# A new order of the four engines' work in a mixer step of a one-layer MetaFormer

## The diff under test

The list of every engine is put in another order. TensorE mixes the first half of the channels, transposes the next image's rows and then mixes the second half. ScalarE repeats the last 64 channels of `xn` (GpSimd did), copies the transposed next rows ahead of all its scaled pieces, copies `x2t` and the attended rows after five of its ten pieces instead of after seven, and takes the first norm's deviation at the end of the step before instead of in the step itself. VectorE takes the first statistics before the second norm, normalises ahead of `split_o`, maps the keys behind `split_x_low`, and does the low part of two weight splits out of four (one before); GpSimd does two (three before).

```diff
--- before.py
+++ after.py
@@ -588,17 +588,10 @@
                     ins = pool.tensor_scalar(vx[:, :, i, :], vs[:, :, :], piece[:, i:i + 1], 1.0, ALU.mult, ALU.mult)
                 ins.then_inc(vx_pool, 1)
 
-            def repeat_last(rows, ready, done, s, k):
-
-                reach_alone(pool, pool_passed, (ready, s.n(k + 1)))
-                copy_on(pool, rows[:, :, C:CX], rows[:, :, P:C]).then_inc(done, 1)
-
             def step_a(s):
-                if batches(s, 1):
-                    repeat_last(xn, xn_ok, xn_twice, s, 1)
                 if batches(s, 0):
                     scale_v(s, 0)
-                if parts(s, 0) and s.slot(0, U) != 2:
+                if parts(s, 0) and s.slot(0, U) < 2:
                     split_low(pool, pool_passed, s, 0)
                 if batches(s, -4) and not counts_late(s):
                     count_rows(pool, pool_passed, s, -4)
@@ -840,19 +833,18 @@
                 if s.number() == 0:
                     dve.wait_ge(small_in, 16 * 10)
 
-                for k, stage in ((-3, moments2), (-3, invert2), (-3, normalise2), (-5, store_gap),
-                                 (1, statistics), (-2, split_o),
-                                 (1, moments), (0, q_map), (1, invert), (-4, add_bias), (-5, add_region), (1, normalise),
+                for k, stage in ((-3, moments2), (1, statistics), (1, moments), (-3, invert2), (-3, normalise2), (-5, store_gap),
+                                 (0, q_map), (1, invert), (1, normalise), (-2, split_o), (-4, add_bias), (-5, add_region),
                                  (-4, largest), (-5, own_ranks), (-1, lambda s, k: own_heads(s, k, 0)), (-4, experts),
-                                 (-5, sum_places), (0, k_map), (-1, lambda s, k: own_heads(s, k, 1)),
-                                 (1, split_x_low), (-4, one_hot),
+                                 (-5, sum_places), (-1, lambda s, k: own_heads(s, k, 1)),
+                                 (1, split_x_low), (0, k_map), (-4, one_hot),
                                  (-2, residual), (-2, statistics2)):
                     if batches(s, k):
                         stage(s, k)
                     if stage is split_o:
                         for part in shared_parts(s, dve):
                             split_low(dve, dve_passed, part, 0)
-                    if stage is residual and parts(s, 0) and s.slot(0, U) == 2:
+                    if stage is residual and parts(s, 0) and s.slot(0, U) >= 2:
 
                         split_low(dve, dve_passed, s, 0)
                     if stage is one_hot and batches(s, -4) and counts_late(s):
@@ -973,6 +965,12 @@
                 reach(act, q_ps_ok, s.n(k))
                 act.activation(xh[:, :, :], xt[:, :, :], ACT.Copy).then_inc(xh_ok, 1)
 
+            def spread1(s, k):
+
+                reach(act, mv_ok, s.n(k + 1))
+                reach(act, rstd_ok, s.n(k))
+                act.activation(std1[:, :], mv[:, s.slot(k, 2), :, 1], ACT.Sqrt, scale=1.0 + EPS_LN, bias=eps[:, 0:1]).then_inc(std_ok, 1)
+
             def scale_v(s, first, last):
                 for i in range(first, last):
                     ins = act.activation(vx[:, :, i, :], vs[:, :, :], ACT.Copy, scale=piece[:, i:i + 1])
@@ -989,6 +987,19 @@
                 else:
                     reach_alone(act, act_passed, (raw_in, s.linear(16 * 7, 16 * arrived)))
                 act.activation(high, src, ACT.Copy).then_inc(high_ok, 1)
+
+            def copy_attended(s, k):
+                reach(act, orow_ok, s.n(k + 1))
+                reach(act, xt_ps_ok, at_most(s.n(k + 2 + 1), BATCH))
+                attended = orow_ps.rearrange("p (j c) -> p j c", j=J)
+                act.activation(o_rows[:, :, 0:C], attended, ACT.Copy)
+                act.activation(o_rows[:, :, C:CX], attended[:, :, P:C], ACT.Copy).then_inc(orow_copied, 1)
+
+            def copy_x2t(s, k):
+                reach(act, x2_ps_ok, s.n(k + 1))
+                reach(act, xl_ok, at_most(s.n(k + 4 + 1), BATCH))
+                act.activation(x2t[:, 0, :], xt_ps[:, 0, :], ACT.Copy)
+                act.activation(x2t[0:CB, 1, :], xt_ps[0:CB, 1, :], ACT.Copy).then_inc(x2t_ok, 1)
 
             def step_a(s):
                 if batches(s, -2):
@@ -1004,44 +1015,39 @@
                     for j in range(J):
                         ins = act.activation(vs[:, j, :], kv_ps[j][:, C:2 * C], ACT.Copy)
                     ins.then_inc(v_ok, 1)
-                if batches(s, 1):
-                    reach(act, mv_ok, s.n(1 + 1))
-                    reach(act, rstd_ok, s.n(1))
-                    act.activation(std1[:, :], mv[:, s.slot(1, 2), :, 1], ACT.Sqrt, scale=1.0 + EPS_LN, bias=eps[:, 0:1]).then_inc(std_ok, 1)
+                if batches(s, 1) and s.number() is not None and s.number() < 0:
+                    spread1(s, 1)
                 if parts(s, 0):
                     split_part(s, 0)
                 for part in shared_parts(s, act):
                     split_part(part, 0)
+                if batches(s, 1):
+                    reach(act, xn_ok, s.n(1 + 1))
+                    act.activation(xn[:, :, C:CX], xn[:, :, P:C], ACT.Copy).then_inc(xn_twice, 1)
+                    copy_xt(s, 1)
+                    split_x_high(s, 1)
                 if batches(s, 0):
                     reach(act, v_ok, s.n(0 + 1))
                     reach(act, mix_ok[1], s.n(0))
                     if s.number() == 0:
                         act.wait_ge(dve_made, DVE_CONSTANTS)
-                    scale_v(s, VX_POOL, VX_POOL + 1)
-                if batches(s, 1):
-                    copy_xt(s, 1)
-                    split_x_high(s, 1)
+                    scale_v(s, VX_POOL, VX_POOL + 5)
+                if batches(s, -3):
+                    copy_x2t(s, -3)
+                if batches(s, -1):
+                    copy_attended(s, -1)
                 if batches(s, 0):
-                    scale_v(s, VX_POOL + 1, PIECES - 3)
-                if batches(s, -1):
-                    reach(act, orow_ok, s.n(-1 + 1))
-                    reach(act, xt_ps_ok, at_most(s.n(1 + 1), BATCH))
-                    attended = orow_ps.rearrange("p (j c) -> p j c", j=J)
-                    act.activation(o_rows[:, :, 0:C], attended, ACT.Copy)
-                    act.activation(o_rows[:, :, C:CX], attended[:, :, P:C], ACT.Copy).then_inc(orow_copied, 1)
-                if batches(s, -3):
-                    reach(act, x2_ps_ok, s.n(-3 + 1))
-                    reach(act, xl_ok, at_most(s.n(1 + 1), BATCH))
-                    act.activation(x2t[:, 0, :], xt_ps[:, 0, :], ACT.Copy)
-                    act.activation(x2t[0:CB, 1, :], xt_ps[0:CB, 1, :], ACT.Copy).then_inc(x2t_ok, 1)
-                if batches(s, 0):
-                    scale_v(s, PIECES - 3, PIECES - 2)
+                    scale_v(s, VX_POOL + 5, VX_POOL + 7)
                 if batches(s, -2):
                     reach(act, mv2_ok, s.n(-2 + 1))
                     reach(act, rstd2_ok, s.n(-2))
                     act.activation(std2[:, :], mv2[:, :, 1], ACT.Sqrt, bias=eps[:, 1:2]).then_inc(std2_ok, 1)
                 if batches(s, 0):
-                    scale_v(s, PIECES - 2, PIECES)
+                    scale_v(s, VX_POOL + 7, VX_POOL + 8)
+                if batches(s, 2):
+                    spread1(s, 2)
+                if batches(s, 0):
+                    scale_v(s, VX_POOL + 8, PIECES)
 
             a_steps(act, step_a)
             act.wait_ge(gap_ok, BATCH)
@@ -1105,20 +1111,18 @@
                         (qb[:, c], xh[:, 1, :]), (qb[:, c], xl[:, 1, :])])
                 ins.then_inc(q_ps_ok, 1)
 
-            def mix_kv(s, k):
+            def mix_kv(s, k, h):
 
                 reach(pe, k_ok, s.n(k + 1))
-                for h in range(2):
-                    reach(pe, kvbd_ok[h], s.n(k))
+                reach(pe, kvbd_ok[h], s.n(k))
                 reach(pe, vx_pool, s.n(k + 1))
                 reach(pe, vx_act, s.n(k + 1))
-                for h in range(2):
-                    for j in range(J):
-                        for g in range(HALF // PAIR):
-                            c = slice(h * HALF + g * PAIR, h * HALF + (g + 1) * PAIR)
-                            ins = pe.matmul(mix_ps[h][g * PAIR:(g + 1) * PAIR, :], ks[:, j, c], vx[:, j, :, c],
-                                            start=j == 0, stop=j == J - 1, tile_position=(0, g * PAIR))
-                    ins.then_inc(mix_ok[h], 1)
+                for j in range(J):
+                    for g in range(HALF // PAIR):
+                        c = slice(h * HALF + g * PAIR, h * HALF + (g + 1) * PAIR)
+                        ins = pe.matmul(mix_ps[h][g * PAIR:(g + 1) * PAIR, :], ks[:, j, c], vx[:, j, :, c],
+                                        start=j == 0, stop=j == J - 1, tile_position=(0, g * PAIR))
+                ins.then_inc(mix_ok[h], 1)
 
             def project_out(s, k):
                 reach(pe, ol_ok, s.n(k + 1))
```

(3 more changed lines are left out.)

## The program it belongs to

```python
def _L0_conv_ref(x, ln_gamma, ln_beta, w_qkv, w_out, b_out, w_piece):
    mu = jnp.mean(x, axis=-1, keepdims=True)
    var = jnp.mean((x - mu) ** 2, axis=-1, keepdims=True)
    xn = (x - mu) * jax.lax.rsqrt(var + LN_EPS) * ln_gamma + ln_beta
    qkv = xn @ w_qkv
    q, k, v = jnp.split(qkv, 3, axis=-1)
    q = jax.nn.relu(q) + EPS_ATTN
    k = jax.nn.relu(k) + EPS_ATTN
    # q, k, v in 12 heads of 16 channels
    kv = jnp.einsum('bhnwd,bhnwe->bhnde', k, v)
    kv = jnp.einsum('ij,bhjde->bhide', w_piece, kv)
    out = jnp.einsum('bhnwd,bhnde->bhnwe', q, kv)
    return out @ w_out + b_out          # heads joined again
...
x = x + _L0_conv_ref(_ln_c(x), ...)
t = _to_tokens(x)
t = t + _L0_ffn_ref(_ln_t(t), ...)      # shared expert + top 2 of 8, silu(g) * u, weights by softmax
```

## The kernel as it stood

| | |
|---|---|
| median of 3 runs | 1168.29 us (1168.03 to 1168.42) |
| profiled execution, its own time | 1169.01 us |
| its span | 1167.2 us |
| PE busy | 1049.5 us (90%) |
| DVE busy | 833.6 us (71%) |
| POOL busy | 611.3 us (52%) |
| ACT busy | 573.8 us (49%) |

### One profiled run, no edit

The page is one execution under the profiler, slowest core; times in us unless marked ns, Lnnn a source line. Parts: engine busy times, 40 slices in busy tenths (PEclk is TensorE's granted clock), DMA queues, the critical chain, the costliest instruction groups (busy, mean ns, idle before and its releaser), DMA issues.

```text
span 1167.2 us, 31379 instructions
## 1 busy us (share of the span) xinstructions
PE 1049.5 (90%) x8681; PEld 911.0 (78%) x8682; DVE 833.6 (71%) x2261; ACT 573.8 (49%) x1378; POOL 611.3 (52%) x904
## 2 busy tenths in 40 slices
PE   2999999999999985399999999999999999999997
PEld 2666665666666653399999999899999999999997
DVE  4688788888888778255555555555555568888888
ACT  2777776777767763133333333333333333433332
POOL 3358888888888876455555555555555530000000
PEclk9999999999999996699999999999999999999999
DMA  2442222222322222122222222222222225555554
GB/s 56 134 134 73 80 84 71 66 72 79 88 63 73 76 68 74 39 65 69 65 67 68 67 68 67 68 67 68 63 67 68 67 67 172 168 166 165 163 166 126
DMA packets 144165, 102.85 MB, mean 88 GB/s; under 512 B 62226, under 2 KB 137300, under 8 KB 144084
## 3 DMA queue, kind: packets, MB, share of 16 engines
q1 hardware_dynamic: 126932, 69.56, 22.0%
q0 software_dynamic: 17152, 32.27, 9.0%
HBM read 62.11 MB, written 39.65 MB: 87 GB/s over the span
## 4 chain that ended last, share of the span: by engine, by line
PE 55%; issue 3%; DMA 1%; DVE 0%; POOL 0%; ACT 0%; SPq 0%; POOLq 0%; DVEq 0%
PE bank L1076 31%; PE bank L1244 15%; PE bank L1255 6%; PE bank L1222 4%; DMA y_rows<-vx,tile_dest 1%; DMA vx<-xn_rows,tile_ids 0%; DMA vx<-xn_rows 0%; POOL table L578 0%; DVE ol L911 0%; ACT oh L1055 0%; DVE vx L936 0%; DVE vx L951 0%; DVE vx L924 0%; DVE vx L946 0%; DVE xl L915 0%
## 5 line engine op out<-in xcount | busy, mean ns | idle before, releaser
L1055 ACT ACTIVATE oh<-bank 128x384 fp32r<-128x384 f32 x200 | 98.2, 491 | 320.0 <-PE bank L1255 318.3
L626 POOL DMA_INDIRECT y_rows<-vx,tile_dest x136 | 133.7, 983 | 169.1 <-DMA y_rows<-vx,tile_dest 108.5
L978 ACT ACTIVATE vx<-vs,piece 128x384 f32<-128x384 f32 x320 | 175.0, 606 | 76.1 <-PE bank L1119 76.1
L931 DVE TENSOR_TENSOR vx<-vx,bank 128x384 f32<-128x384 f32 x200 | 110.8, 554 | 139.4 <-ACT vx L1064 119.2
L1244 PE MATMUL bank<-wd,oh 128*128 (+1 forms) x600 | 175.7, 347 | 2.4 <-DVE ol L911 2.3
L1076 PE MATMUL bank<-wa_h,xh 128*128 (+1 forms) x400 | 153.8, 384 | 26.0 <-issue 26.0
L578 POOL DMA_INDIRECT table<-ids,place x128 | 127.1, 993 | 56.3 <-issue 31.1
L619 POOL DMA_INDIRECT vx<-xn_rows,tile_ids x133 | 128.0, 963 | 48.2 <-issue 38.1
L1064 ACT ACTIVATE vx<-bank 128x384 f32<-128x384 f32 x200 | 98.3, 492 | 99.7 <-PE bank L1076 99.7
L911 DVE TENSOR_TENSOR ol<-bank,oh 128x384 fp32r<-128x384 f32 x200 | 111.5, 557 | 42.7 <-ACT oh L1055 40.0
L946 DVE TENSOR_REDUCE vx<-bank 128x192 f32<-128x384 f32 x200 | 111.4, 557 | 38.7 <-PE bank L1244 38.7
(11 more groups left out here) (192 smaller groups left out, 2275.1 us busy)
## 6 DMA issues: line engine op xcount, KB each, us to landing
vx<-y_rows SPq DMA_DIRECT2D x64, 192.0 KB, 2.5
vx<-xn_rows SPq DMA_DIRECT2D x64, 128.0 KB, 2.2
xin<-in_x_dram SPq DMA_DIRECT2D x32, 192.0 KB, 2.5
res_rows<-res SPq DMA_DIRECT2D x32, 192.0 KB, 2.7
xn_rows<-xn SPq DMA_DIRECT2D x32, 192.0 KB
xin<-res_rows SPq DMA_DIRECT2D x64, 96.0 KB, 2.1
out_dram<-vx SPq DMA_DIRECT2D x64, 96.0 KB, 1.7
table<-fill SPq DMA_DIRECT2D x5, 832.0 KB, 5.0
```

The lines of the kernel that those rows point to most:

```text
L626: pool.indirect_dma_start(y_rows, bass.IndirectOffsetOnAxis(ap=tile_dest[:, slot:slot + 1], axis=0), yo[:, slot, :], None).then_inc(y_put[ ...
L978: ins = act.activation(vx[:, :, i, :], vs[:, :, :], ACT.Copy, scale=piece[:, i:i + 1])
```

## Forecast, written ahead of the run

TensorE was taken to set the 13.3 us mixer step; of a 31 us ceiling, 32 x 0.55 = 18 us would be kept, so 1168.3 - 18 = 1150 us, 8 in 10 between 1138 and 1164.

## Measured

Slower: a run takes 2.1% more time than it did.

| | before | changed |
|---|---|---|
| median | 1168.36 us (4 runs, 1168.03 to 1169.50) | 1191.99 us (4 runs, 1189.03 to 1197.42) |
| profiled execution / its span | 1169.01 / 1167.2 us | 1189.71 / 1187.9 us |

The ratio is 1.0206, with a 95% interval of 1.0164 to 1.0248: the changed kernel is slower, by 1.6 to 2.5%. Of its four runs the two longer ones also show the lower mean clock of TensorE over the span, 0.959 and 0.957 against 0.964 and 0.965.

What follows compares the result with a forecast made beforehand.

Steps and rivals of the forecast that it cites:

- its two waits: TensorE in the mixer, ahead of two groups of transposes: 14.7 us in 15 steps, 0.98 us a step.
- the wait for ScalarE's late copies: TensorE ahead of transposes, for copies ScalarE makes behind scaled pieces: 10.3 us between 200 and 400 us, aimed at by the change.
- GpSimd loses the repeat and one split in four: GpSimd in the mixer: loses 0.32 us a step and 1.44 us in one step of four, so it can follow.
- the chain behind it gives back nearly half: VectorE's second split, moments, ScalarE's deviation, mixture matmuls: gives back nearly half the ceiling, 0.55 us a step kept.
- VectorE's wait for the second deviation: VectorE in the mixer: waits 24.5 us in 15 steps, 1.63 us each, so it works 11.7 us a step.
- VectorE's own work: VectorE in the mixer: 11.7 us a step, some 12.4 us in two steps of four with the second split.
- the new chain costs 0.2 us a step more: Strongest slower case, VectorE through ScalarE to TensorE: 0.2 us over the replaced waits every step, 1175 us; slower chance 0.10.
- that wait, 4.4 us in 200 us: TensorE ahead of transposes, for last channels GpSimd repeats only after its scatters: 4.4 us; ScalarE is to repeat them itself.
- 18 were forecast: Whole kernel: 32 x 0.55 = 18 us gained, of a ceiling of 31 us.
- the 0.55 of the forecast: Mixer step: 0.55 us kept of the 0.98 us that TensorE's two waits cost.

## Afterwards

### Why the prediction was wrong

The main cause of the slower time is a load that comes too late for its new place. The change moved VectorE's first statistics from behind the second norm to ahead of it, but the rows that they read are loaded only when the residual of the step before has freed their slot, and they land about 2.5 us later. With the statistics and the deviation alone put back, the changed kernel took 1168.0 us instead of 1192.0, which is the time of the kernel before (ratio 0.9994, 0.9977 to 1.0010). With the load issued a step earlier instead, into a fifth slot, the wait was gone and 26 mixer steps, the even stretch from about 75 to 420 us, took 332.8 instead of 359.0 us; the same slot in the kernel before left them at 342.6 us. Of the loss in the profiled runs 16.4 us lie in these 26 steps; 6.2 us lie in the steps ahead of them, where a second wait counts (the last point below). On the DMA side the Trainium skill, "DMA: Bandwidth & Descriptors", Rules for kernel authors, advises to issue a load early and wait on its semaphore late. The trace agrees: the load of 2.5 us cost nothing where the rows were asked for 4.1 us after its issue, and 20.5 us in 14 steps where VectorE asked too soon, in the step looked at 0.9 us after.

Point by point:

- *TensorE sets the step, and without its two waits it would allow 12.35 us.* As a limit this held: where the late load was taken out, the shortest steps took 12.32 to 12.34 us. On average the steps at full clock took 12.69 to 12.96 there: the wait for ScalarE's late copies had gone (10.3 to 0.0 us in 200 us), but TensorE still stood 5.0 to 9.4 us for the repeated channels.
- *GpSimd loses the repeat and one split in four, so it can follow.* It kept pace, and in the changed kernel it waits 16.7 us for TensorE, 4.8 before. But it gained no time by it: its scaled pieces took 820 instead of 688 ns each, 0.8 us a step, about the 0.7 that it had lost. Why is not shown.
- *VectorE now gets a second weight split, and the chain behind it gives back nearly half.* This is the step that failed. The chain was the right one, from VectorE's moments through ScalarE's deviation and last two pieces to the mixture matmuls, but its head was not the split. The split takes 0.745 us, once in four steps, and with it back on GpSimd the kernel still took 1190.3 us. The head is the DMA of the input rows, a wait that the prediction had at nothing and that was 20.5 us in 14 steps between 200 and 400 us. The prediction read VectorE's wait for the second deviation, 24.5 us, as free time and did not ask what else came to an end in it: the load of the next rows, issued 3.3 us before that wait ended (at 300.38 and 303.63 us of the trace before). VectorE's own work, put at 11.7 us a step, was 11.3 (51 of 60 us busy), so the split had more room than was reckoned.
- *At worst the new chain costs 0.2 us a step more than the waits that it replaces.* In the steps at full clock it was 0.15 us more (13.33 against 13.18 us). The rest was not in the sum: in seven of 26 steps the granted clock fell to 1.2 GHz after TensorE had stood, and these steps took 15.10 us. They hold 13.4 of the 16.4 us that the 26 steps lost.
- *ScalarE repeats the channels instead of GpSimd, and that wait, 4.4 us in 200 us, goes.* This failed too. It fell to 0.5 us only while the late load held TensorE up elsewhere; with the statistics put back it was 9.4 us. ScalarE's list puts the repeat behind a weight split that waits for its own load. In the step that ended at 55.8 us of the changed kernel TensorE stood 2.42 us for it in the middle of the mixture, and the step took 15.17 us; with the repeat put first it took 11.56, and the whole kernel 1182.0 instead of 1192.0 us. With the statistics put back and the repeat first, the kernel took 1163.1 us, 0.5% less than before (0.35 to 0.74%): the rest of the new order does gain, but 4.6 us where 18 were forecast. TensorE's wait for the repeat was still 5.8 us there, now behind VectorE's normalised rows.

What stays open: in that last kernel the steps at full clock gained 0.49 us each, near the 0.55 of the forecast, yet only 4.6 us came out at the end. One step of 17.13 us in its profiled run, the slowest of five, takes back some 4 us of 12.7: in it VectorE's split of the rows' low part took 3.10 us instead of about 0.74 while GpSimd scaled its pieces, TensorE stood 2.32 us behind it, and the clock fell. Why that one instruction took so long is not shown. A later start of the sixth step takes 1.8 us; the rest, 2.6 us, lies behind the last of the 26 steps, where the time varies between 747 and 752 us from kernel to kernel, and was not followed up.

### What to carry to other kernels

Before a stage is moved ahead in an engine's list, look up what frees the buffer that it reads and when its load is issued: a wait that looks idle may be the time in which a transfer lands, and the stage then needs one more slot or its old place. The same holds for moving work to another engine: it inherits every wait that stands ahead of it in that engine's list, so the copy that TensorE needs goes ahead of work that waits for data nobody needs yet. Judge a gap in front of TensorE by the granted clock of the microseconds behind it, and not by its own length alone.

### What the runs showed of the hardware

The clock fell after short gaps. In a step of the changed kernel TensorE stood 1.88 us, from 113.89 to 115.77; the clock was then granted at 0.50 from 116 to 118 us and at 0.67 in the next microsecond, although TensorE was busy throughout, and twelve mixture matmuls took 3.33 instead of 1.92 us. The Trainium skill, "TensorE: Matmul & The Clock Gate", Part 1, says that the lower clock is the default state and that activity lifts it. The recovery seen here agrees: with TensorE busy the clock was back at 1.00 in the microsecond from 119 us.

The length of the gap alone does not tell whether the clock falls. Of the changed kernel's waits ahead of the mixture, those of the seven steps with a lowered clock lasted 0.66 to 1.88 us, while others of 1.76 and 1.81 us left it at 1.00. The kernel before, whose longest wait of TensorE in its 26 steps was 0.8 us, kept full clock in all of them. How often such a wait lowers the clock differs from run to run: in the 26 steps 23.3 us of it went with seven lowered steps in the changed kernel, and 19.6 us with two in the one with the repeat put first. Four runs of the latter took 1172.4 us at a mean clock of 0.973, 1179.9 at 0.969, 1184.1 at 0.963 and 1188.3 at 0.962.
